# Adjacency columns packed by node: blocks of 30 chunks in place of 24

**Profiler page.** One profiled execution on the slowest core, in us unless ns is written; L12 is line 12 of the kernel. 1 busy time (PEld: TensorE's weight loads), 2 busy tenths in 40 slices (PEclk: granted clock), 3 DMA queues, 4 the chain that ended last, 5 costly groups with the idle time before them and its releaser, 6 DMA issues. The chain is left out here.

```text
span 11375.4 us, 147081 instructions
## 1 busy us (share of the span) xinstructions
PE 6951.6 (61%) x54172; PEld 5416.6 (48%) x54172; DVE 6830.5 (60%) x8396; ACT 2783.4 (24%) x2569; POOL 6382.7 (56%) x6717
## 2 busy tenths in 40 slices
PE   9955555555555555699999999433333333333335
PEld 4433333333333333599989999423333333333334
DVE  4488888888888888522232222566565656565655
ACT  4333333333333333300000000212121212121212
POOL 4377777777777777100000000577777777777775
PEclk9967667776676776799999999766666666666667
DMA  9933433333433333599979999444444444444442
GB/s 384 396 124 124 134 124 134 124 134 124 134 124 134 124 134 124 189 356 355 356 271 357 356 355 335 120 107 114 107 114 107 112 108 113 108 112 109 112 109 72
DMA packets 584835, 2027.39 MB, mean 178 GB/s; under 512 B 194808, under 2 KB 351026, under 8 KB 459666
## 3 DMA queue, kind: packets, MB, share of 16 engines
q1 hardware_dynamic: 307986, 1289.00, 33.6%
q0 software_dynamic: 206272, 317.25, 11.9%
q10 hardware_dynamic: 70496, 420.11, 10.2%
HBM read 1391.34 MB, written 634.49 MB: 178 GB/s over the span
## 5 line engine op out<-in xcount | busy, mean ns | idle before, releaser
L1270 POOL DMA_INDIRECT big<-Pd,mt x3223 | 3041.4, 944 | 1073.5 <-issue 981.9
L414 POOL DMA_INDIRECT big<-Yd,ix x3223 | 3041.1, 944 | 1013.9 <-issue 981.9
L512 PE MATMUL ps<-ring 128*128 128x490 bf16 x3225 | 1408.2, 536 | 1709.4 <-DVE ring L450 1709.4
L1391 PE MATMUL ps<-big 128*128 128x384 bf16 x2151 | 565.8, 425 | 2470.2 <-DVE big L1304 2470.2
L447 DVE TENSOR_TENSOR ring<-ps,vw 128x2940 bf16<-128x2940 f32 x538 | 1729.7, 3215 | 478.6 <-PE ps L514 476.8
L512 PEld LDWEIGHTS ps<-ring 128*128 128x128 bf16 x3225 | 415.4, 129 | 2465.5 <-issue 1604.1
L1391 PEld LDWEIGHTS ps<-big 128*128 128x128 bf16 x2151 | 244.6, 119 | 2693.0 <-DVE big L1304 2501.9
L646 PE MATMUL ps<-big,cb 128*128 128x192 bf16 x13230 | 1115.2, 246 | 0.0
L646 PEld LDWEIGHTS ps<-big,cb 128*128 128x128 bf16 x13230 | 1084.7, 98 | 11.4
L533 ACT ACTIVATE big<-ps 128x1470 bf16<-128x1470 f32 x536 | 766.1, 1467 | 1291.4 <-PE ps L514 1285.2
L533 ACT ACTIVATE Z<-ps 128x1470 bf16<-128x1470 f32 x539 | 771.6, 1467 | 1219.1 <-PE ps L514 1219.1
(11 more groups left out here) (218 smaller groups left out, 11635.7 us busy)
## 6 DMA issues: line engine op xcount, KB each, us to landing
Yd<-big SPq DMA_DIRECT2D x196, 1024.0 KB, 8.8
Aj<-Z SPq DMA_DIRECT2D x68, 2940.0 KB
big<-Aj SPq DMA_DIRECT2D x136, 1470.0 KB, 8.3
cb<-Aj ACTq DMA_DIRECT2D x136, 1470.0 KB, 8.4
Aj<-big SPq DMA_DIRECT2D x67, 2940.0 KB, 9.5
cb<-Aj SPq DMA_DIRECT2D x134, 1470.0 KB, 8.4
Z<-Aj ACTq DMA_DIRECT2D x134, 1470.0 KB, 8.4
dr<-in_dstr SPq DMA_DIRECT2D x135, 1152.0 KB, 7.8
```

The lines of the kernel that those rows point to most:

```text
L414: e.indirect_dma_start(gv[j][:, k, 0:64], None, table, bass.IndirectOffsetOnAxis(ap=ix[j][:, k:k + 1], axis=0)).then_inc(sm[f"g{j}"], 16)
L512: nc.tensor.matmul(PS[q][:, 0:W * NT], olo[r][:, c, :], one[r][:, c, :], start=True, stop=False)
L1270: e.indirect_dma_start(gv[j][:, k, :], None, Pd, bass.IndirectOffsetOnAxis(ap=mt[j][:, k:k + 1], axis=0)).then_inc(sm[f"g{j}"], 16)
L1391: last = nc.tensor.matmul(ag, oh[j][:, k, :], parts[q][:, 3 * P * c:3 * P * (c + 1)], start=(k == 0), stop=(k == chunks - 1))
```

**Timings so far.**

| what | value |
|---|---|
| median of 3 runs | 11377.56 us |
| the profiled execution's own time | 11377.18 us |
| its span | 11375.4 us |
| PE busy | 6951.6 us (61%) |
| DVE busy | 6830.5 us (60%) |
| POOL busy | 6382.7 us (56%) |
| ACT busy | 2783.4 us (24%) |
| DMA over the span | 2027.39 MB, mean 178 GB/s |

**Reference program.**

```python
# layer 0: an edge-typed pass over the edges
s = segment_sum(x[src] * edge_weight, edge_type * N + dst)
h = einsum('rni,rio->no', s, W) + bias           # W from comp and basis
# layer 1: two convolutions with the same normalised adjacency
m = h @ W
agg = segment_sum(m[src] * norm[:, None], dst) + b
# layer 2: an edge MLP, summed over dst; layer 3: each node's own sum
```

**Patch.** A block is 30 chunks in the typed pass and the convolutions, 108 blocks; the edge MLP keeps its 24. ScalarE copies each chunk's five columns by themselves, to the place that the chunk's first node has in the block (its offset is loaded into a register). Copies are in order, one waiting for the one before, as neighbours overlap. The block has 128 columns in place of 120, one for each of its nodes, and `slot` has one entry a node. The order of VectorE's work in a turn is changed: the second group follows the first, and the preparation of the next block comes behind the one-hot of the block. The two memory areas of `Aj` blocks are cleared once, and three more operations on GpSimd count blocks whose last chunk begins too far in.

```diff
+KA = 30
+NA = -(-E // (P * KA))
 W = 5
-D = K * W
+D = P
-        Aj = [dram(f"Aj{j}", (NB // 2 + 1, P, 2 * HD), BF16) for j in range(2)]
+        Aj = [dram(f"Aj{j}", (NA // 2 + 1, P, 2 * HD), BF16) for j in range(2)]
...
+                nc.gpsimd.memset(Z[:, :], 0.0)
...
-                e.wait_ge(sm["fl"], 13)
+                e.wait_ge(sm["fl"], 16)
...
-            aw = [a.rearrange("p (c t s d) -> p t c s d", c=NT, t=TR, s=3) for a in aj]
+            aw = [a.rearrange("p (c d) -> p c d", c=NT) for a in aj]
+            of = [loc(f"of{j}", [1, KA], I32) for j in range(2)]
...
-                    for k in range(KL if at(b, NB - 1) else K):
+                    for k in range(LA if at(b, NA - 1) else KA):
                         e.indirect_dma_start(
...
             def vector(e):
...
+                    nc.vector.tensor_tensor(of[j][:, :], mt[j][0:1, 3 * KA:4 * KA],
+                                            mt[j][0:1, 3 * KA:3 * KA + 1].to_broadcast([1, KA]), ALU.subtract)
...
                     if not first:
-                        e.wait_ge(sm["cm2"], c0)
+                        e.wait_ge(sm["cm0"], five[0])
                     e.wait_ge(sm["vw"], n)
-                    group(j, 0, n)
+                    group(j, 0)
+                    e.wait_ge(sm["cm0"], five[1])
+                    group(j, 1)
+                    e.wait_ge(sm["pe"], n)
+                    nc.vector.tensor_tensor(oh[:, 0:kn, :], bc_t(iof[:, 0:P], kn, P), bc_f(rl[j][:, 0:kn], kn, P), ALU.is_equal)
+                    e.wait_ge(sm["cm0"], five[2])
                     if not first:
                         e.wait_ge(sm["mul"], b)
                     if not last:
                         prep(b + 1, 1 - j, 16 * (i + 1 + j), reg(e, b + 2))
-                    e.wait_ge(sm["cm0"], c1)
-                    group(j, 1, n)
-                    e.wait_ge(sm["pe"], n)
-                    nc.vector.tensor_tensor(oh[:, 0:kn, :], bc_t(iof[:, 0:P], kn, P), bc_f(rl[j][:, 0:kn], kn, P), ALU.is_equal)
-                    if not last:
-                        e.wait_ge(sm["cm2"], c1)
-                        group(j, 2, n)
+                    group(j, 2)
                     if not first:
                         add(b - 1, 1 - j)
                     if not last:
                         weight(1 - j)
-                        e.wait_ge(sm["cm0"], c2)
-                        group(j, 3, n)
+                    for g in range(3, -(-kn // GC)):
+                        e.wait_ge(sm["cm0"], five[g])
+                        group(j, g)
...
             def tensor(e):
...
+                        if t >= 2:
+                            e.wait_ge(sm[copied(t - 2)], five[g])
+                        elif not first:
+                            e.wait_ge(sm[copied(t)], five[0])
...
             def scalar(e):
...
-                    for t in range(TL if at(b, NB - 1) else TR):
-                        e.wait_ge(sm[f"cm{t % 4}"], done[t // 4])
-                        nc.scalar.activation(aw[j][:, t], trip[t % 2], ACT.Copy).then_inc(sm[f"av{t % 4}"], 1)
+                    def offsets(t):
+                        return {k: e.value_load(of[j][0:1, k:k + 1], min_val=0, max_val=D - W) for k in members(t, kn)}
...
+                    ahead = offsets(0)
+                    for t in trips(kn):
+                        g, h = t // 2, t % 2
+                        if t:
+                            e.wait_ge(sm[f"cm{h}"], five[g + 1])
+                        now = ahead
+                        for k in members(t, kn):
+                            c, q = k - GC * g, 2 + 3 * h + k % 3
+                            if c:
+                                e.wait_ge(sm[f"a{c - 1}"], five[g + 1])
+                            elif g:
+                                e.wait_ge(sm["a5"], five[g])
+                            nc.scalar.activation(aw[j][:, :, bass.ds(now[k], W)],
+                                                 PS[q][:, 0:W * NT].rearrange("p (d c) -> p c d", c=NT),
+                                                 ACT.Copy).then_inc(sm[f"a{c}"], 1)
+                        if t + 1 in trips(kn):
+                            ahead = offsets(t + 1)
...
         def conv(table, tag, stores):
...
-                    for u in range(3):
-                        nc.vector.memset(buf[u][:, HD:HB], 0.0).then_inc(sm["zf"], 1)
...
-                    blocks(e, turn)
-                    add(NB - 1, 0)
+                    blocks(e, turn, NA)
+                    add(NA - 1, (NA - 1) % 2)
```

More of the change, by code:

```diff
@@ L29 @@
 NCH = NB * K
-MW = 5 * K + 1
+MW = 4 * K + 1
+KA = 30
+NA = -(-E // (P * KA))
+LA = -(-E // P) - (NA - 1) * KA
+NPA = NA * KA * P - E
+NCA = NA * KA
+MA = 5 * KA + 1
 W = 5
-D = K * W
+D = P
 HD = NT // 2 * D
[L34 to L37, removed]
+GN = 5
+GC = 6
+GM = KA - (GN - 1) * GC
+TR = 2 * GN
+TL = -(-LA // 3)
+RS = GM * ((W + 1) * NT + P)
 PC_N = 7
@@ L64, in build @@
         basei = sb("basei", [P, NB + 1], I32)
-        basef = sb("basef", [P, NB + 1])
+        basea = sb("basea", [P, NA + 1], I32)
+        basef = sb("basef", [P, NA + 1])
         X = sb("X", [P, NT * 64])
@@ L83, in build @@
         OH = [big[:, (j + 2) * KB * P:(j + 3) * KB * P] for j in range(2)]
-        mt = [sb(f"mt{j}", [P, MW], I32) for j in range(2)]
-        ix = [sb(f"ix{j}", [P, K], I32) for j in range(2)]
+        mt = [sb(f"mt{j}", [P, MA], I32) for j in range(2)]
+        ix = [sb(f"ix{j}", [P, KA], I32) for j in range(2)]
         rel = [sb(f"rel{j}", [P, K]) for j in range(2)]
@@ L122, in edge_phase, with blocks @@
             phase(GENERAL + names, lambda sm, block, s: body(sm | own, block, s))
-        def blocks(e, turn, between=None):
+        def blocks(e, turn, count, between=None):
             turn(0, 0, 0)
@@ L127, in blocks, with short_blocks @@
                 between()
-            with e.Fori(0, NB // 2, 1) as i:
+            with e.Fori(0, (count - 1) // 2, 1) as i:
                 turn(2 * i + 1, 1, i)
                 turn(2 * i + 2, 0, i + 1)
-        def short_blocks(e, turn):
+            if count % 2 == 0:
+                turn(count - 1, 1, count // 2 - 1)
+        def short_blocks(e, turn, count):
             turn(0, 0, 0)
-            with e.Fori(0, NB // 2 - 1, 1) as i:
+            with e.Fori(0, count // 2 - 1, 1) as i:
                 turn(2 * i + 1, 1, i)
                 turn(2 * i + 2, 0, i + 1)
-            turn(NB - 2, 1, NB // 2 - 1)
-            turn(NB - 1, 0, NB // 2)
+            if count % 2:
+                turn(count - 2, 1, count // 2 - 1)
+            turn(count - 1, (count - 1) % 2, (count - 1) // 2)
         def at(b, n):
@@ L238, in _ @@
                            lambda: nc.gpsimd.tensor_tensor(da, da, hi_, ALU.add),
+                           lambda: nc.gpsimd.tensor_tensor(by_block(lo_), by_block(df[:, 0:NCA]), first_of(df), ALU.subtract),
+                           lambda: nc.gpsimd.tensor_scalar(lo_, lo_, P - W - 0.5, None, ALU.is_gt),
+                           lambda: nc.gpsimd.tensor_tensor(da, da, lo_, ALU.add),
                            lambda: nc.gpsimd.tensor_scalar(da, da, 0.5, None, ALU.is_gt))
@@ L314, in _ @@
                 link = chain(e, sm["sl"])
[L315 to L321, removed]
+                link(nc.vector.tensor_copy(basef[:, :], basea[:, :]))
+                nc.vector.tensor_scalar(p1, pcol[:, :], 1.0, None, ALU.add)
+                link(nc.vector.tensor_tensor(own, basef[:, 1:NA + 1], basef[:, 0:NA], ALU.subtract))
+                link(nc.vector.tensor_scalar(own, own, pcol[:, :], None, ALU.is_gt))
+                nc.vector.tensor_scalar(slot[:, :], own, p1, 1.0, ALU.mult, ALU.subtract)
                 evac(e, 0, "cv", nc.vector.tensor_copy, range(8, NT - 8))
-                e.wait_ge(sm["fl"], 13)
+                e.wait_ge(sm["fl"], 16)
                 nc.vector.tensor_reduce(cnt, da, AX.X, ALU.add).then_inc(sm["fc"], 1)
@@ L358, in loc @@
                 return s.enter_context(nc.sbuf_tensor(name, shape, dt))
-            gv = [big[:, K * 65 * j:K * 65 * (j + 1)].rearrange("p (k f) -> p k f", f=65) for j in range(2)]
-            o0, o1 = K * 130, K * 130 + K * P
+            gv = [a[:, 0:KA * 65].rearrange("p (k f) -> p k f", f=65) for a in (big, loc("gv1", [P, KA * 65]))]
+            o0, o1 = KA * 65, KA * 65 + KA * P
             oh = big[:, o0:o1].rearrange("p (k n) -> p k n", n=P)
             aj = [Z[:, 0:HD].bitcast(BF16), big[:, o1:o1 + HD].bitcast(BF16)]
-            aw = [a.rearrange("p (c t s d) -> p t c s d", c=NT, t=TR, s=3) for a in aj]
+            aw = [a.rearrange("p (c d) -> p c d", c=NT) for a in aj]
@@ L369, in typed_pass @@
-            cl = [loc(f"cl{j}", [P, 2 * K], I32) for j in range(2)]
-            vw = [loc(f"vw{j}", [P, 2 * K]) for j in range(2)]
-            TL = -(-KL // 3)
+            one = [ring[j][:, 0:GM * W * NT].rearrange("p (k v) -> p k v", v=W * NT) for j in range(2)]
```

(131 more changed lines are left out.)

114 lines of the change are left out of this document (55 added, 59 removed).

**Estimate beforehand.** GpSimd's gathers were to bind the typed pass (unchanged), DMA at 370 GB/s the convolutions: 11377.6 - 406 + 10 = 10982 us. Predicted 10985 us, range 10920 to 11100; faster 0.95, same 0.01, slower 0.04.

**Effect.** Change in run time: -0.23%.

The changed kernel takes 11352.88 us (median of 21 runs, 11350.95 to 11358.09), the kernel before 11378.38 us in the same runs. The ratio is 0.9977 (95% interval 0.9971 to 0.9984): faster by 0.23%, where 3.5% was forecast. The profiled execution took 11350.81 us, its span is 11349.0 us.

A forecast was written before the change was run, and what follows sets the result against it.

The forecast's parts named there:

- The convolutions, 203 us less each: Both convolutions: 108 blocks at 8.7 us, with DMA at 370 GB/s, make 940 us a convolution, 203 us less.
- The typed pass keeps its time, as the gathers bind: Typed pass: GpSimd's gather issues set the pace, 1.248 us a chunk; with 3223 chunks still, it keeps its 4.02 ms.
- thirty single copies in a chain, each with an offset, should be near 25 us, under the same limit: Typed pass, ScalarE: thirty chained single copies with offsets take near 25 us a block, under the 37.4 us of gathers.
- VectorE's ring "under the limit": Typed pass: VectorE's 31 us for 30 chunks plus some 5 us waiting for TensorE, and more, against 37.4 us of gathers.
- The other side: Typed pass: ScalarE's chained copies with loads take 1.4 us a chunk, 490 us more, kernel 11470 us; slower 0.04.
- 10 us for the last block and the clearing: Whole kernel: 10 us added for the longer last block and the clearing.

**Why the prediction was right in the convolutions and wrong in the typed pass.**

The main cause: the change gave ScalarE a load of an offset from a tile for every chunk and put three of them behind three chained copies in one queue. A block of the typed pass took 41.2 us instead of the 37.4 us of its gathers, and the pass 4429 us instead of 4022. With the same loads put between the copies, and nothing else changed, the pass took 4143 us, and the kernel 11060.27 us instead of 11352.88; with no loads at all it took 11056.71 us.

The second cause is the place of the preparation, in which VectorE computes the indices of the next block's gathers: the change moved it later. With the loads between the copies and the preparation back in front, the pass took 4023 us and the kernel 10935.37 us. So, in this order, 286 of the 407 us lost belong to the loads and 120 to the preparation. In the other order the first step is small: with the preparation alone put back, the kernel fell only to 11309.87 us, as the loads still set the pace: TensorE then waited 1542 us for ScalarE's copies from 700 to 4600 us, where with the change it had waited 1231.

- *The convolutions, 203 us less each.* Fewer blocks at nearly the same time a block was right; which engine limits them was not. The prediction let the DMA engines bind at 370 GB/s, 8.7 us a block. They moved 379 GB/s at a busy share of 0.98, and TensorE waited for them only at the first load, 27.9 us for both convolutions. So TensorE binds, and 108 blocks of 8.47 us replace 135 of 8.46. The gain was 227.2 and 226.0 us, 453 in place of 406.
- *The typed pass keeps its time, as the gathers bind.* This failed, by 407 us. The step was "thirty single copies in a chain, each with an offset, should be near 25 us, under the same limit". They took ten trips of three copies, 3.5 us each, 35 us: a copy is about 0.8 us with its handover, and a load 0.45 us of the queue, of which only one copy in three hides anything. No row stood behind the 25 us; the rows had three chunks in one instruction of 1467 ns, and nothing on a single copy or on a load.
- *Limits side by side.* The second fault of the same step is that it set 25 us beside 37.4 us of gathers as if each engine had the block to itself. ScalarE has not: while TensorE aggregates (sums a block's gathered rows, 8.1 us) it makes no new columns, and ScalarE has copied the last two trips 2.7 us before the aggregation ends. In one block, aggregation 8.1, the matmuls of the first trip 1.1, start of ScalarE 3.6 (three loads with no copy to hide them), eight trips 27.1 and the last matmuls 1.4 add up to 41.3 us. Trips of 35 us by themselves would have stayed under 37.4; in one ring with an aggregation they did not.
- *VectorE's ring "under the limit".* In this ring VectorE and TensorE wait in turn for what the other hands on. The forecast of it was also off, by less. The prediction had 31 + 5 us "and more after the longer aggregation" under 37.4 us. With the loads between the copies, with none, or with one copy for three chunks, the block stood at about 38.6 us and the kernel at 11057 to 11060 us. With none, TensorE waited for VectorE alone in the pass. With the loads between the copies and the preparation in front of the second group it took 10935.37 us, and only there were the gathers unbroken again. That kernel lies in the range that was forecast: the two orders are what the forecast missed.
- *The other side.* The prediction named the mechanism that came: copies in a chain with loads, 1.4 us a chunk. The pass ran at 4429 / 3223 = 1.374 us a chunk. It was priced at 11470 us, the forecast of 10982 and 490 us more, and so 117 us too high: at 1.374 us the pass is 84 us shorter than at 1.4, and the convolutions gained 47 us more than was taken off. What is left, 12 us, is the next item. So it came out as a small gain, 11377.6 + 427 - 453 = 11352 us, with the 427 us by which the convolutions begin later. The forecast gave this side, as slower, 4 in 100 and drew the range, 10920 to 11100 us, as if it could not happen. That the kernel still came out faster was luck: two large terms nearly cancel.
- *10 us for the last block and the clearing.* Some 20 us: the first convolution starts 426.8 us later, the last gather is issued 404.5 us later. Off, but small.
- *What the trace after suggests.* GpSimd's wait for the indices of the next block, 459.7 us, looks like the loss. With the preparation alone put back in its old place the kernel took 11309.87 us, only 43 us less, and GpSimd then waited 389.4 us for the aggregation. That wait was slack of a stage paced elsewhere.

**What to carry to other kernels.**

When a change swaps few large instructions for many small ones that take an address from a register, cost the queue as well as the engine: the register load, and what it stands behind. Put each load behind an instruction that runs long enough to hide it; here the order alone was worth 293 us. Add up the ring that hands buffers round, aggregation and all, before comparing engines one by one with the slowest, and before blaming a wait, ask whether the stage that waits is the one that sets the pace: putting the indices back early only renamed it.

**What the runs showed of the hardware.**

A load of a register from a tile took 277 ns in the median on ScalarE's queue. But the three at the start of a block (2027.0 to 2030.4 us), when ScalarE had been idle behind the aggregation, took 873 to 911 ns each, which is most of the 3.6 us between the first finished chunks and the first copy. Why these are slower, no run here tells. The Trainium skill, in "DMA: Bandwidth & Descriptors", section "Latency and other measured facts", gives about 600 ns as the floor of a tensor_load, without saying from which memory. This trace does not agree for a load from a tile, with 277 ns in the median, and the measurement decides.

The convolution read its blocks at 379 GB/s for 500 us with TensorE at 1.00 clock and not waiting. The Trainium skill, in the same page's section "Specifications", has about 358 GB/s as the limit of HBM for a core, worked out as half of a stack's rate for two cores; this trace, with one core running the program, is above it.

The granted clock changes within a block. Windows of the kernel after around one aggregation (it begins at 2017.7 us; columns: the window, its length, busy us and instructions of PE, PEld, DVE, ACT and POOL, the granted clock, DMA share, GB/s):

```profile
2012.80:2017.70 4.90, 3.04 (x12) 1.21 (x13) 4.90 (x2) 2.26 (x4) 3.77 (x4) 0.50 0.15 28
2017.70:2019.70 2.00, 2.00 (x11) 2.00 (x10) 1.73 (x3) 1.77 (x3) 1.53 (x2) 0.50 0.16 31
2019.70:2021.70 2.00, 2.00 (x13) 2.00 (x13) 0.00 (x0) 0.94 (x3) 1.39 (x3) 0.65 0.09 18
2021.70:2023.70 2.00, 2.00 (x21) 2.00 (x20) 0.00 (x0) 1.39 (x2) 1.70 (x2) 1.00 0.22 37
```

TensorE had waited for copies between the trips and was busy 3.04 of the 4.90 us before. It entered the aggregation at the lower level, 1.2 GHz, starting 11 matmuls in 2 us, and was at 2.4 GHz, with 21 matmuls in 2 us, in the last of these windows. So aggregations differ from block to block: six of 30 chunks in the kernel after took 7.4 to 8.2 us, nine of 24 chunks in the kernel before 5.2 to 7.5 us.

It is tempting to make the clock a cause of the longer block, as the typed pass had 0.63 in place of 0.70. The weight loads of all aggregations from 700 to 4600 us do not bear that out (before, then after in two rows):

```profile
L520 PEld LDWEIGHTS ps<-big 128*65 128x65 f32 x6240 | 821.0, 159 | 100.6 <-DVE big L487 95.0 <-issue 5.7
...
L554 PEld LDWEIGHTS ps<-big,gv 128*65 128x65 f32 x2820 | 371.4, 158 | 12.2 <-issue 12.2
L554 PEld LDWEIGHTS ps<-big 128*65 128x65 f32 x2820 | 367.8, 156 | 12.2 <-issue 12.2
```

With two weight loads a chunk this is 821.0 us for 3120 chunks before and 739.2 us for 2820 after, 0.26 us a chunk in both. With the loads of offsets between the copies it is 0.24 us, and with the preparation in front as well 0.23 us.
